# A Mamba2 layer with a feed-forward on one core: work moved in the queues of GpSimd and VectorE at the start, at the change of batch and in the last step

### What does this kernel compute?

```python
proj = hidden_states @ in_proj_w.T                 # hidden_states: layernorm of x
gate, xBC, dt = split(proj)
x, Bm, Cm = split(silu(conv(xBC) + conv_b))
scores = einsum('bclhn,bcshn->bchls', Cc, Bc) * Lmat      # Lmat = tril(exp(cs_l - cs_s))
Ydiag = einsum('bchls,bcshp->bclhp', scores, xdt)
states = einsum('bclhn,bchl,bclhp->bchpn', Bc, decay_states, xdt)
Yoff = einsum('bclhn,bchpn,bchl->bclhp', Cc, prev, exp(cs))
y = Ydiag + Yoff + x * D
yg = y * silu(gate)
rstd = rsqrt(mean(square(yg by group)) + EPS)
x = x + (yg * rstd * norm_w) @ out_proj_w.T
x = x + (layernorm(x) @ sign) * softplus(scale)
```

### What was edited?

Four things move. At the start the output rows 0 to 5 are loaded and split in later slots. In slot 56 GpSimd makes the decayed x first of all, then the mask, and the low parts of the weights for slots 56 and 57 at its end; VectorE makes the mean square ahead of output rows 2 and 3 (also in slot 120). In the last step GpSimd makes y's low part for seven of the eight slots, ahead of the inverse root. In slot 121 VectorE no longer makes the low parts of output rows 6 and 7; it makes them in slot 122.

```diff
-        FIRST_O = {-5: range(0, 2), -3: range(2, 4), -2: range(4, 6), 0: range(6, 8)}
-        FIRST_O_SPLIT = {-4: range(0, 2), -3: range(2, 4), -1: range(4, 6), 1: range(6, 8)}
+        FIRST_O = {-5: range(0, 2), -2: range(2, 4), -1: range(4, 6), 0: range(6, 8)}
+        FIRST_O_HIGH = {-4: range(0, 2), -2: range(2, 4), 0: range(4, 6), 1: range(6, 8)}
+        FIRST_O_LOW = {-3: range(0, 2), -2: range(2, 4), 0: range(4, 6), 1: range(6, 8)}
+        SWITCH = (G - 1) * SLOTS
+        POOL_LOW = range(STEPS * SLOTS - SLOTS, STEPS * SLOTS - 1)
...
-                split_o(Slot(0), FIRST_O_SPLIT.get(sl.q0, ()))
+                split_o(Slot(0), FIRST_O_HIGH.get(sl.q0, ()))
...
                 first_stages(sl, {"norm": norm_root})
+                if sl.q0 == SWITCH:
+                    decayed(sl)
                 if sl.next:
                     mask_inputs(sl.at(1))
                     mask(sl.at(1))
-                if sl.cur and leaves(sl):
+                if sl.cur and leaves(sl) and sl.q0 != SWITCH:
                     decayed(sl)
                 if sl.cur:
                     skip(sl)
+                if sl.q0 - 1 in POOL_LOW:
+                    y_low(sl.at(-1))
                 if sl.older and sl.k % 2 == 1:
                     group_root(sl.at(-2))
...
-                split_w(next_tiles(sl)[w_first:])
+                if sl.q0 == SWITCH:
+                    split_w(next_tiles(sl.at(-1)))
+                if sl.q0 != SWITCH - 1:
+                    split_w(next_tiles(sl)[w_first:])
+
+            def y_low(sl):
+                pool.wait_ge(y_hi, sl.n() + 1)
+                pool.tensor_tensor(ylo[:], xs[sl.par][ytile(sl)], yhi[:].bitcast(F32), ALU.subtract).then_inc(y_lo, 1)
...
-                if sl.prev:
+                if sl.prev and sl.q0 - 1 not in POOL_LOW:
                     y_low(sl.at(-1))
+                if sl.q0 == LAST + 2:
+                    split_o(sl.at(-1), range(6, 8))
...
                 convolve(sl, conv[0 if input_late else 1:])
-                if sl.cur and sl.q0 >= SLOTS and sl.k < 2:
+                square_first = sl.q0 in (SWITCH, LAST)
+                if square_first:
+                    mean_square(sl.at(-1))
+                if sl.cur and sl.q0 >= SLOTS and sl.k < 2 and sl.q0 != LAST + 1:
                     split_o(sl, range(sl.k * HT + 2, (sl.k + 1) * HT))
...
-                split_o(Slot(0), FIRST_O_SPLIT.get(sl.q0, ()))
-                if sl.prev and sl.k % 2 == 0:
+                split_o(Slot(0), FIRST_O_LOW.get(sl.q0, ()))
+                if sl.prev and sl.k % 2 == 0 and not square_first:
                     mean_square(sl.at(-1))
```

### What does the profiler show before the change?

The page is one execution under the profiler, slowest core; times in us unless marked ns, Lnnn a source line. Parts: engine busy times, 40 slices in busy tenths (PEclk is TensorE's granted clock), DMA queues, the critical chain, the costliest instruction groups (busy, mean ns, idle before and its releaser), DMA issues.

```text
span 1644.6 us, 28739 instructions
## 1 busy us (share of the span) xinstructions
PE 1611.1 (98%) x9824; PEld 1281.9 (78%) x9824; DVE 1372.5 (83%) x1970; ACT 1189.9 (72%) x2343; POOL 1060.1 (64%) x1051
## 2 busy tenths in 40 slices
PE   6999999999999999999999999999999999999989
PEld 5777777787777878777787777878778787777767
DVE  6779696988969798795987969799796978969797
ACT  4676868677686867867677686877868777686863
POOL 3366675667667576674767667576675657667573
PEclk9999999999999999999999999999999999999989
DMA  4743423434333243433333233243433334342321
GB/s 136 206 129 109 134 87 106 135 105 136 96 121 120 93 136 98 135 116 124 136 105 131 100 114 125 94 131 102 137 115 97 114 104 142 109 137 86 127 78 39
DMA packets 105744, 191.09 MB, mean 116 GB/s; under 512 B 28673, under 2 KB 32129, under 8 KB 105345
## 3 DMA queue, kind: packets, MB, share of 16 engines
q1 hardware_dynamic: 105600, 189.26, 35.7%
HBM read 183.45 MB, written 5.77 MB: 115 GB/s over the span
## 4 chain that ended last, share of the span: by engine, by line
PE 92%; DVE 3%; ACT 2%; issue 2%; POOL 1%; DMA 0%; SPq 0%; DVEq 0%; ACTq 0%; POOLq 0%
PE proj_ps L465 47%; PE out_ps L465 21%; PE y_ps L594 8%; PE st_ps L607 6%; PE y_ps L599 5%; PE xT_ps L570 3%; PE xT_ps L557 1%; PE misc_ps L577 1%; DVE olo L1193 1%; ACT seg L795 0%; PE misc_ps L576 0%; POOL wlo L905 0%; DMA acc<-in_x 0%; ACT whi L712 0%; ACT ohi L811 0%
## 5 line engine op out<-in xcount | busy, mean ns | idle before, releaser
L905 POOL TENSOR_TENSOR wlo<-wraw,whi 128x512 fp32r<-128x512 f32 x288 | 369.3, 1298 | 208.2 <-ACT whi L712 205.6
L465 PE MATMUL proj_ps<-hThi,whi 128*128 128x512 f32 x1152 | 466.1, 405 | 4.5 <-DVE bc L1147 3.0
L465 PE MATMUL proj_ps<-hThi,wlo 128*128 128x512 f32 x1152 | 451.1, 392 | 0.0
L465 PE MATMUL proj_ps<-hTlo,whi 128*128 128x512 f32 x1152 | 449.8, 390 | 0.0
L795 ACT ACTIVATE seg<-seg,dtcs 128x128 f32<-128x128 f32 x1024 | 314.4, 391 | 60.0 <-POOL seg L937 59.8
L965 POOL TENSOR_TENSOR sq<-ysq 128x256 f32<-128x256 f32 x128 | 124.8, 975 | 296.8 <-ACT ysq L776 296.8
L1147 DVE SCALAR_TENSOR_TENSOR xs<-proj_ps,par,xs 128x511 f32<-128x511 f32 (+2 forms) x384 | 286.4, 746 | 13.7 <-ACT xs L741 4.6
L465 PEld LDWEIGHTS proj_ps<-hThi,whi 128*128 128x128 f32 x1152 | 217.0, 188 | 51.0 <-POOL wlo L905 5.7
L465 PEld LDWEIGHTS proj_ps<-hThi,wlo 128*128 128x128 f32 x1152 | 216.7, 188 | 48.1
L465 PEld LDWEIGHTS proj_ps<-hTlo,whi 128*128 128x128 f32 x1152 | 217.3, 189 | 41.9 <-issue 0.7
L465 PE MATMUL out_ps<-ohi,yhi 128*128 128x512 f32 x512 | 232.1, 453 | 0.4 <-issue 0.4
(11 more groups left out here) (182 smaller groups left out, 2819.9 us busy)
## 6 DMA issues: line engine op xcount, KB each, us to landing
wraw<-in_w SPq DMA_DIRECT2D x288, 256.0 KB, 2.9
csb<-cs_scratch SPq DMA_DIRECT2D x128, 512.0 KB, 4.2
oraw<-in_ow SPq DMA_DIRECT2D x122, 256.0 KB, 2.8
out<-acc SPq DMA_DIRECT2D x7, 256.0 KB, 2.0
xs<-in_ow SPq DMA_DIRECT2D x6, 256.0 KB, 3.8
acc<-in_x SPq DMA_DIRECT2D x4, 256.0 KB, 3.7
acc<-in_x SPq DMA_DIRECT2D x1, 1024.0 KB, 7.3
hT_scratch<-ohi SPq DMA_DIRECT2D x1, 1024.0 KB, 5.0
```

The lines of the kernel that those rows point to most:

```text
L465: last = pe.matmul(out, a(kt), m(kt), start=start and kt == 0 and i == 0, stop=stop and kt == n_k - 1 and i == 2)
L905: pool.tensor_tensor(wlo[:, j % RING], wraw[:, j % RING], whi[:, j % RING].bitcast(F32), ALU.subtract).then_inc(w_lo, 1)
```

### How long did it take before?

| what | value |
| --- | --- |
| time, median of 3 runs | 1645.9 us (1645.71 to 1646.15) |
| profiled execution, its own time | 1646.42 us |
| its span | 1644.6 us |
| mean granted TensorE clock | 0.995 |
| PE busy | 1611.1 us (98%) |
| DVE busy | 1372.5 us (83%) |
| ACT busy | 1189.9 us (72%) |
| POOL busy | 1060.1 us (64%) |
| PE waits for the mean square (L1243) | 5.2 us in 3 waits, longest 2.9 us |
| PE waits for y's sum (L1160) | 3.6 us, one wait |
| PE waits for a tap (L1147) | 3.0 us, one wait |
| PE waits for the decayed x (L954) | 2.2 us, one wait |
| y's low part on DVE (L1188) | 0.69 us each |

### What was predicted before the run?

TensorE, busy 98% of the span, was taken as the bound, so only shortened waits could win: 1645.9 - 2.7 (start) - 2.5 (switch) + 0.4 (last step) = 1641.1 us, range 1638.0 to 1644.3.

### Did it help?

New time over old: 1.0038, so close to no change.

| what | before | changed |
| --- | --- | --- |
| time, median of 9 runs | 1645.35 us (1644.68 to 1646.15) | 1651.8 us (1650.25 to 1653.1) |
| ratio to before, 95% interval | 1 | 1.0038 (1.0027 to 1.0048) |
| profiled execution, its own time / its span | 1646.42 / 1644.6 us | 1653.1 / 1651.3 us |
| mean granted TensorE clock | 0.995 | 0.992 |
| DVE / ACT / POOL busy | 1372.5 / 1189.9 / 1060.1 us | 1366.0 / 1186.6 / 1067.1 us |

The change makes the kernel slower by about 6.4 us. To see where, the same instruction is followed through both timelines: VectorE's mean square, made 64 times.

What follows compares the result with a forecast made beforehand.

Steps and rivals of the forecast that it cites:

- Start: Ahead of the convolution's taps: output rows moved behind the taps end TensorE's 3.00 us wait for a tap, winning about 2.7 us.
- Switch, the input loads: Change of batch: input loads behind the first weight's later low part go out about 770.2, not 765.70; TensorE waits for them.
- so I leave about 1.3 us of gain here: Change of batch: gain left from the removed 2.18 us wait once TensorE waits for the later input loads.
- the 2.18 us won: Change of batch: TensorE's wait of 2.18 us goes, as the decayed x no longer stands behind weights' low parts and mask.
- both waits: Change of batch: the waits of 2.18 us (decayed x) and 2.06 us (mean square), both forecast to go.
- way to a slower kernel: Late loads cost more than both switch waits, start's rows delay first steps, GpSimd's queue holds last-step slots: about 1649.5 us; slower 0.04.
- Switch, the mean square: Change of batch: the 2.06 us wait for the mean square goes, but y's low part close behind caps the gain at 1.2 us.
- Last step, the mean square: Last step: the mean square made earlier wins 0.8 us of its 2.95 us.
- Last step, the two rows: Last step: the 3.62 us wait is caused by two output rows that now come later.
- Last step, GpSimd: Last step: y's low part over 1 us against 0.69, root and addition behind it, sign matrix 1 us later; step loses 0.4 us.

### Why was the prediction wrong?

The main cause: at the change of batch GpSimd makes the low parts of two weight tiles last, and SyncE's in-order queue had three quarters of the second input standing behind a load that waits for the first of these. TensorE waited 4.7 us for the input and ran at half its clock for 10.2 us, two of the three waits among them. With only SyncE's order changed, so that the input is issued first, the changed kernel took 1643.0 us in place of 1651.8 and was faster than the kernel before (ratio 0.9981, 0.9971 to 0.9991). The second cause is the last step: with y's low part back on VectorE and the two output rows back in their slot, and nothing else undone, the kernel took 1646.7 us (ratio 1.0003, 0.9993 to 1.0013).

What each stage won or lost is read from the same instruction in the timelines of both kernels, one execution of each.

- Start, forecast as 2.7 us won. The step was that output rows moved behind the convolution's taps end a wait of 3.00 us. Direction and cause right, size too small: alone, this move took the kernel to 1642.05 us, 4.3 us faster than before. The wait of 3.00 us had a stretch behind it in which TensorE ran at half its clock (granted clock 0.97 over 60 to 110 us before, 1.00 after), and this went too. The prediction counted waits and left the clock out. Whether the clock falls behind a wait is partly luck: with this move alone the unchanged wait of 2.15 us at the switch had no slow stretch behind it.
- Switch, the input loads. The prediction saw the chain (loads behind a weight tile behind a low part), and the issue time it gave, about 770.2, was met: 765.98 on a timeline that runs 4.3 us early. The step that failed is "so I leave about 1.3 us of gain here": it priced the late loads at 0.9 us of the 2.18 us won. Before, the first of them went out 8.8 us ahead of TensorE's need; now it went 0.4 us ahead, since the loads were later and TensorE, without its wait, came sooner. TensorE resumed at 770.57, 772.84 and 775.36, from 4.6 us behind the first issue to 7 us behind the last. That cost 4.7 us of waits and, by an estimate from busy time at half clock, 4.3 us of slow work. Together the switch lost 5.6 us where 2.5 were forecast as won; with the input issued first it won 3.9. That the late loads cost more than both waits was part of the prediction's way to a slower kernel, for which it gave a chance of 0.04.
- Switch, the mean square, forecast as 1.2 us won. Its wait of 2.06 us went, as said. The cap was not y's low part but the addition into the output right behind it, with a wait of 1.81 us, so about 0.3 us was won.
- Last step, the mean square, forecast as 0.8 us won: with both other moves of the last step undone, the last step neither wins nor loses (0.03 us), since the waits for y's sum grew from 3.6 to 5.0 us as its own shrank.
- Last step, the two rows. "The wait of 3.62 us is caused by the two rows that now come later" was right, and the prediction took the wait for won. The output product of the same slot needs these rows: a wait of 4.15 us on them stands 7 us further on. With the rows put back alone the kernel took 1650.87 us (ratio 1.0030, 1.0020 to 1.0039), by the ratios 1.3 us less than changed (1.0038, 1.0027 to 1.0048), which isn't clear of the noise: the wait for y's sum was back with 4.52 us. So the 3.62 us counted as won were not won at all.
- Last step, GpSimd. The chain was named rightly (low part, inverse root, addition), and its size wasn't far off: a loss of 0.4 us in all, with 0.8 and 3.62 us counted as won, leaves about 4.8 us for GpSimd's part, and with y's low part put back alone the kernel took 1648.71 us (ratio 1.0014, 1.0005 to 1.0024), by the ratios 3.9 us less than changed. So of the 0.4 us forecast and the 5.6 measured as lost in the last step, what failed are the 4.4 us counted as won. Y's low part took 1.29 to 1.80 us on GpSimd against 0.69 on VectorE, the root stands behind it in every second slot, and the first of the new waits (1.27 us) came while TensorE was at half clock. The last quarter of the sign matrix came later too, as said, but TensorE, held by the rows, didn't wait for it; with the rows put back TensorE waited 1.42 us.

Sum: 4.3 us won at the start, 5.6 lost at the switch, 5.6 lost in the last step, against 2.7 won, 2.5 won and 0.4 lost as forecast. The medians of the two kernels differ by 6.4 us.

### What carries over to other kernels?

Before an operation is moved back in one engine's queue, list every semaphore that it raises and everything that stands behind a wait for it in the other queues, the DMA-issuing engine above all: loads that need nothing belong ahead of a load that waits. A wait that is removed is won only if the next consumer of the moved work isn't a few microseconds further on. And price a wait of TensorE with the stretch at half clock that may follow it: here one of 3.00 us and one of 2.18 us had some 1.5 us more behind them, one of 3.22 us with two short ones up to 4 us, and one of 2.15 us nothing.

### What did the runs show of the hardware?

Whether TensorE falls to the lower level, and how long it stays there, is not given by the wait alone: 3.4 us behind one wait of 2.18 us, none behind the same wait of 2.15 us in another kernel's execution (granted clock 1.00), 10.2 us behind a wait of 3.22 us that was followed by waits of 0.62 and 0.87 us.

VectorE's subtractions of output rows, with two tensor operands in SBUF, run slower beside large operations of GpSimd, and these beside them. Timeline of the kernel before:

```profile
1567.07 1.41 DVE L1193 SCALAR_TENSOR_TENSOR olo<-xs,par,ohi 128x512 fp32r<-128x512 f32 x2
...
1570.32 2.73 DVE L1193 SCALAR_TENSOR_TENSOR olo<-xs,par,ohi 128x512 fp32r<-128x512 f32 x2
1570.96 1.54 POOL L937 TENSOR_SCALAR_AFFINE_SELECT seg<-csb 128x1024 f32<-128x1024 f32 x1
```

The same two subtractions took 1.41 us beside one small operation of GpSimd, 2.73 us beside its 1024-column mask, and 3.44 us in the changed kernel beside y's low part and a part of the sign matrix, which themselves took 1.80 and 1.71 us in place of the 1.27 to 1.30 that such a subtraction takes elsewhere on GpSimd. The Trainium skill, "SBUF — State Buffer", section "Who interferes with whom", says that a VectorE instruction with two SBUF inputs contends with a GpSimd instruction that reads SBUF, for a shared read interface; these rows agree. Moving y's low part to GpSimd did not relieve VectorE of its whole cost: with it back on VectorE, it and the same two rows took 1.21 and 1.80 us, less together than the 3.44 us of the rows alone.
